# A group-major layout and a bias added on eviction in the results stage of a small-experts layer

**Profiler page.** One profiled execution on the slowest core, in us unless ns is written; L12 is line 12 of the kernel. 1 busy time (PEld: TensorE's weight loads), 2 busy tenths in 40 slices (PEclk: granted clock), 3 DMA queues, 4 the chain that ended last, 5 costly groups with the idle time before them and its releaser, 6 DMA issues.

```text
span 3143.4 us, 44229 instructions
## 1 busy us (share of the span) xinstructions
PE 2801.5 (89%) x16984; PEld 2299.6 (73%) x16984; DVE 1721.5 (55%) x3224; ACT 741.0 (24%) x1316; POOL 668.7 (21%) x809
## 2 busy tenths in 40 slices
PE   6999967678889974999999999999999999999970
PEld 4777745556646643888898898898898898888960
DVE  4555468666737556635635535545445446346348
ACT  2333323321122220312312212212222122123110
POOL 1110010000023213123223233233242222222111
PEclk9999988899988977999999999999999999999995
DMA  4000002521011161312413323323223213123145
GB/s 164 4 3 3 1 4 42 96 43 29 13 51 46 57 234 41 101 38 49 106 25 68 87 37 74 77 43 79 64 45 88 53 44 98 37 44 98 34 118 214
DMA packets 288334, 200.32 MB, mean 64 GB/s; under 512 B 154816, under 2 KB 222256, under 8 KB 288176
## 3 DMA queue, kind: packets, MB, share of 16 engines
q1 hardware_dynamic: 260848, 145.92, 16.6%
q0 software_dynamic: 21568, 41.97, 7.6%
q10 hardware_dynamic: 5760, 10.28, 0.9%
HBM read 143.04 MB, written 55.05 MB: 63 GB/s over the span
## 4 chain that ended last, share of the span: by engine, by line
PE 47%; DVE 7%; issue 2%; ACT 2%; DMA 1%; SPq 0%; POOL 0%; DVEq 0%; POOLq 0%
PE e_p_h L1852 8%; PE e_p_y L1869 8%; PE e_p_h L1854 8%; PE e_p_y L1871 8%; PE e_p_y L1870 8%; PE e_p_h L1853 8%; DVE e_w_tr L1693 1%; DVE e_w_l L1700 1%; DVE e_w_l L1699 1%; DMA e_w_raw<-in_L_ffn_fc_w 1%; ACT e_hid L1664 1%; ACT e_w_h L1642 1%; DVE e_hid_h L1722 1%; DVE e_stats L54 1%; DVE e_rows_tr L1706 0%
## 5 line engine op out<-in xcount | busy, mean ns | idle before, releaser
L1722 DVE CAST e_hid_h<-e_hid 128x384 fp32r<-128x384 f32 (+1 forms) x384 | 148.7, 387 | 748.3 <-PE e_p_y L1871 539.3
L1852 PE MATMUL e_p_h<-e_rows_h,e_w_h 128*128 128x384 f32 (+1 forms) x1536 | 545.6, 355 | 6.4 <-DVE e_rows_l L1820 4.0
L1854 PE MATMUL e_p_h<-e_rows_h,e_w_l 128*128 128x384 f32 (+1 forms) x1536 | 546.5, 356 | 0.0
L1853 PE MATMUL e_p_h<-e_rows_l,e_w_h 128*128 128x384 f32 (+1 forms) x1536 | 543.6, 354 | 0.0
L1869 PE MATMUL e_p_y<-e_w_h,e_hid_h 128*128 128x512 f32 x1280 | 506.6, 396 | 0.0
L1870 PE MATMUL e_p_y<-e_w_l,e_hid_h 128*128 128x512 f32 x1280 | 505.1, 395 | 0.0
L1871 PE MATMUL e_p_y<-e_w_h,e_hid_l 128*128 128x512 f32 x1280 | 505.1, 395 | 0.0
L1591 POOL DMA_INDIRECT e_got<-normed_rows,e_index x304 | 311.3, 1024 | 82.0 <-issue 76.9
L1852 PEld LDWEIGHTS e_p_h<-e_rows_h,e_w_h 128*128 128x128 f32 x1536 | 288.9, 188 | 42.8 <-DVE e_w_l L1700 5.8
L1853 PEld LDWEIGHTS e_p_h<-e_rows_l,e_w_h 128*128 128x128 f32 x1536 | 288.7, 188 | 31.1
L1586 POOL TENSOR_TENSOR e_pool_gap<-ones 128x1 f32<-128x1 f32 x184 | 49.8, 273 | 1210.0 <-DVE e_y L1740 811.4
(11 more groups left out here) (303 smaller groups left out, 3759.6 us busy)
## 6 DMA issues: line engine op xcount, KB each, us to landing
e_w_raw<-in_L_ffn_fc_w SPq DMA_DIRECT2D x512, 64.0 KB, 2.1
e_w_raw<-in_L_ffn_fc_w SPq DMA_DIRECT2D x128, 256.0 KB
x_resident<-in_x SPq DMA_DIRECT2D x8, 1024.0 KB, 5.1
f_w<-in_L_ffn_W SPq DMA_DIRECT2D x32, 256.0 KB, 4.4
s_w<-in_L_ffn_W SPq DMA_DIRECT2D x32, 256.0 KB, 3.7
x_rows<-x_resident SPq DMA_DIRECT2D x8, 1024.0 KB, 4.3
normed_rows<-r_xn SPq DMA_DIRECT2D x8, 1024.0 KB, 4.5
sum_rows<-r_xn SPq DMA_DIRECT2D x8, 1024.0 KB, 6.6
```

Of the source, the lines that this page charges most:

```text
L1722: nc.vector.tensor_copy(hid_h[:, bank, 0:w], hid[:, 0:w]).then_inc(s_hh, 1)
L1852: mm(o, hi, rows_h[:, b, cols], start=b == 0, stop=False)
L1853: mm(o, hi, rows_l[:, b, cols], start=False, stop=False)
L1854: last = mm(o, lo, rows_h[:, b, cols], start=False, stop=b == DC - 1)
```

**Starting point.**

| what | value |
|---|---|
| median of three runs | 3145.81 us |
| the profiled execution, its own time | 3145.22 us |
| its span in the trace | 3143.4 us |
| mean granted TensorE clock | 0.942 of full speed |
| TensorE busy | 2801.5 us, 89% |
| VectorE busy | 1721.5 us, 55% |
| ScalarE busy | 741.0 us, 24% |
| second stage of the small experts | 499 to 615 us of the span |
| third stage of the small experts | 616 to 871 us of the span |

**Reference program.**

```python
logits = jnp.einsum('bntd,des->bntes', grouped, Wc) + bc + tie
perm = (logits == jnp.max(logits, axis=-3, keepdims=True)).astype(x.dtype)
permuted = jnp.einsum('bntd,bntes->bnesd', grouped, perm)
inner = jax.nn.relu(jnp.einsum('bnesd,esdf->bnesf', permuted, W1) + b1)
result_permuted = jnp.einsum('bnesf,esdf->bnesd', inner, W2) + b2
result = jnp.einsum('bnesd,bntes->bntd', result_permuted, perm)
x = x + jnp.tanh(g_ffn[0]) * result
```

**Modification.** In the third stage `rows` changes from expert-major, `[P, ES, N]`, to group-major, `[P, N, ES]`. The experts of a set are assigned to ways as 4 q + x where they were 4 x + q, in both stages, so that four neighbouring experts lie in one bank with their results interleaved. The banks become a ring of six. Evictions add b2, which is turned once to `b2_t`: three of the four ways in one instruction on VectorE, the fourth in four instructions on ScalarE. The turned results are then copied by ScalarE. The loops over chunks are unrolled, the first weights of the next chunk are turned ahead of the last combining, each W2 load becomes four loads, and the load of b1 becomes eight.

```diff
@@ groups_inner @@
-            sp.dma_start(b1_n[:], a["L0_ffn_b1"].rearrange("(a q) f -> a (q f)", q=4)).then_inc(s_b, 16)
+            for j in range(SETS):
+                sp.dma_start(b1_n[4 * j:4 * j + 4, :].rearrange("a (q f) -> a q f", q=4),
+                             a["L0_ffn_b1"][NPS * j:NPS * (j + 1), :].rearrange("(q a) f -> a q f", q=4)).then_inc(s_b, 16)
...
-                    for e in range(NPS):
-                        r = slice(F * (e % 4), F * (e % 4) + F)
-                        last = mm(p_a[r, j, e // 4 * N:(e // 4 + 1) * N], w[:, j % WB, e, :], rows[:, NPS * j + e, :],
-                                  start=True, stop=True)
+                    for x in range(4):
+                        for q in range(4):
+                            r, e = slice(F * q, F * q + F), 4 * q + x
+                            last = mm(p_a[r, j, x * N:(x + 1) * N], w[:, j % WB, e, :], rows[:, NPS * j + e, :],
+                                      start=True, stop=True)
@@ groups_results @@
-        rows = sb("rows", [P, ES, N])
+        rows = sb("rows", [P, N, ES])
+        def bank(n, q):
+            return (WAYS * n + q) % RING
+        def by_neighbours(c, j, q):
+            n = SETS * c + j
+            e = NPS * j + QUAD * q
+            return rows[:, :, e:e + QUAD], p_w[:, bank(n, q), :].rearrange("p (n a) -> p n a", a=QUAD), e
 SyncE, W2 loads
-                    sp.dma_start(w[:, j % WB], a["L0_ffn_W2"][NPS * j:NPS * (j + 1), bass.ds(c * P, P), :]
-                                 .rearrange("e p f -> p e f")).then_inc(s_w[j % WB], 16)
+                for x in range(QUAD):
+                    sp.dma_start(w[:, j % WB, x], a["L0_ffn_W2"][NPS * j + x:NPS * (j + 1):QUAD, c * P:(c + 1) * P, :]
+                                 .rearrange("q p f -> p q f")).then_inc(s_w[j % WB], 16)
 ScalarE
-                    for q in range(2):
-                        copy(rows[:, NPS * j + q:NPS * (j + 1):4, :], p_w[:, q, :].rearrange("p (a n) -> p a n", a=QPS), s_w2e[q])
+                    to, src, e = by_neighbours(c, j, 1)
+                    for x in range(QUAD):
+                        last = nc.scalar.activation(to[:, :, x], src[:, :, x], ACT.Identity, scale=1.0, bias=b2_t[:, c, e + x:e + x + 1])
+                    last.then_inc(s_w2e[1], 1)
+                for t in range(NT):
+                    m = NT * c + t
+                    act.wait_ge(s_rt, m + 1)
+                    if m >= 2:
+                        act.wait_ge(s_o, m - 1)
+                    nc.scalar.activation(res[:, t % 2].rearrange("e g d -> e (g d)"), p_a[:, t % 2, :], ACT.Copy).then_inc(s_rte, 1)
 VectorE
-                    for q in range(2, 4):
-                        nc.vector.tensor_copy(rows[:, NPS * j + q:NPS * (j + 1):4, :],
-                                              p_w[:, q, :].rearrange("p (a n) -> p a n", a=QPS)).then_inc(s_w2e[q], 1)
+                    for q in (0, 2, 3):
+                        to, src, e = by_neighbours(c, j, q)
+                        nc.vector.tensor_tensor(to, src, b2_t[:, c, e:e + QUAD].unsqueeze(1).broadcast_to([P, N, QUAD]),
+                                                ALU.add).then_inc(s_w2e[q], 1)
-                    nc.vector.tensor_tensor(res[:, t % 2], p_a[:, t % 2, :].rearrange("e (g d) -> e g d", g=GPT),
-                                            b2[:, bass.ds(c * P, P)].unsqueeze(1).broadcast_to([ES, GPT, P]),
-                                            ALU.add).then_inc(s_rte, 1)
 TensorE, products of a set
-                    for q in range(4):
-                        pe.wait_ge(s_w2e[q], n)
-                            last = mm(p_w[:, q, e * N:(e + 1) * N], w2_t[r, j % 2, e, :], k.inner[r, QPS * j + e, :],
+                for q in range(WAYS):
+                    before, way = bank_before(n, q)
+                    if before >= 0:
+                        pe.wait_ge(s_w2e[way], before + 1)
+                        last = mm(p_w[:, bank(n, q), :].rearrange("p (n a) -> p n a", a=QUAD)[:, :, x], w2_t[r, n % 2, x, :],
+                                  k.inner[r, QUAD * j + x, :], start=True, stop=True)
 TensorE, turning of a tile
-                        last = nc.tensor.transpose(p_a[:, t % 2, g * P:(g + 1) * P], rows[:, :, group_at(t, g)], k.ident[:])
+                    last = nc.tensor.transpose(p_a[:, t % 2, g * P:(g + 1) * P], rows[:, group_at(t, g), :], k.ident[:])
 TensorE, order
-            with pe.Fori(0, DC) as c:
+            pe.wait_ge(s_b, 16)
+            for c in range(DC):
+                last = nc.tensor.transpose(p_a[:, 1, c * P:(c + 1) * P], b2[:, c * P:(c + 1) * P], k.ident[:])
+            last.then_inc(s_bt, 1)
...
+                    if t + 1 < NT:
+                        turn(c, t + 1)
+                    elif c + 1 < DC:
+                        pe.wait_ge(s_rte, NT * c + NT - 1)
+                        weights(SETS * (c + 1))
+                    combined(c, t)
```

More of the change, by code:

```diff
@@ L703, in _ @@
             mm = nc.tensor.matmul
-            pe.wait_ge(s_b, 16)
+            pe.wait_ge(s_b, 16 * SETS)
             nc.tensor.transpose(p_a[:, 0, 0:QUADS], b1_n[:], k.ident[0:QUADS, 0:QUADS]).then_inc(s_b1t, 1)
@@ L725, in _ @@
                     pe.wait_ge(s_w[j % WB], 16 * (SETS // WB * c + j // WB + 1))
-                    for e in range(NPS):
-                        r = slice(F * (e % 4), F * (e % 4) + F)
-                        last = mm(p_a[r, j, e // 4 * N:(e // 4 + 1) * N], w[:, j % WB, e, :], rows[:, NPS * j + e, :],
-                                  start=True, stop=True)
+                    for x in range(4):
[3 more added lines that the diff above has]
+                                      start=True, stop=True)
                     last.then_inc(s_w1, 1)
 def groups_results(nc, k, a):
+    QUAD, WAYS, RING = 4, 4, 6
     with ExitStack() as cx:
@@ L739, in groups_results, with bank_before, combined_bank @@
         sem = lambda n: nc.alloc_semaphore("s_" + n)
-        rows = sb("rows", [P, ES, N])
-        w = sb("w", [P, WB, NPS, F])
-        w2_t = sb("w2_t", [P, 2, QPS, P])
-        res, b2 = sb("res", [ES, 2, GPT, P]), sb("b2", [ES, D])
+        rows = sb("rows", [P, N, ES])
+        w = sb("w", [P, WB, QUAD, WAYS, F])
+        w2_t = sb("w2_t", [P, 2, QUAD, P])
+        res, b2, b2_t = sb("res", [ES, 2, GPT, P]), sb("b2", [ES, D]), sb("b2_t", [P, DC, ES])
         p_a = ps("p_a", [P, 2, 512])
[L745 to L748, removed]
+        p_w = ps("p_w", [P, RING, 512])
+        s_b, s_bt, s_b2, s_w = sem("bias"), sem("bias_transposed"), sem("bias_copied"), [sem("w%d" % n) for n in range(WB)]
+        s_wt, s_wte, s_w2, s_w2e = sem("w2_transposed"), sem("w2_copied"), sem("second"), [sem("second_copied_%d" % q) for q in range(WAYS)]
         s_rt, s_rte, s_o, s_res = sem("result_transposed"), sem("result_copied"), sem("combined"), sem("res")
         block = cx.enter_context(nc.Block())
+        def bank(n, q):
+            return (WAYS * n + q) % RING
+        def bank_before(n, q):
+            m = WAYS * n + q - RING
+            return m // WAYS, m % WAYS
+        def combined_bank(c, t):
+            return bank(SETS * (c + 1) + 1, t % 2)
+        def by_neighbours(c, j, q):
+            n = SETS * c + j
+            e = NPS * j + QUAD * q
+            return rows[:, :, e:e + QUAD], p_w[:, bank(n, q), :].rearrange("p (n a) -> p n a", a=QUAD), e
         @block.sync
@@ L754, in _ @@
             sp.dma_start(b2[:], a["L0_ffn_b2"]).then_inc(s_b, 16)
-            with sp.Fori(0, DC) as c:
-                for j in range(SETS):
-                    sp.wait_ge(s_wt, SETS * c + (j - WB + 1 if j >= WB else 0))
-                    sp.dma_start(w[:, j % WB], a["L0_ffn_W2"][NPS * j:NPS * (j + 1), bass.ds(c * P, P), :]
-                                 .rearrange("e p f -> p e f")).then_inc(s_w[j % WB], 16)
+            for n in range(SETS * DC):
+                c, j = n // SETS, n % SETS
+                if n >= WB:
+                    sp.wait_ge(s_wt, n - WB + 1)
+                for x in range(QUAD):
+                    sp.dma_start(w[:, j % WB, x], a["L0_ffn_W2"][NPS * j + x:NPS * (j + 1):QUAD, c * P:(c + 1) * P, :]
+                                 .rearrange("q p f -> p q f")).then_inc(s_w[j % WB], 16)
@@ L761, in _, with weights @@
         @block.scalar
         def _(act):
[L763 to L770, removed]
+            def weights(n):
+                act.wait_ge(s_wt, n + 1)
+                if n >= 2:
+                    act.wait_ge(s_w2, n - 1)
+                nc.scalar.activation(w2_t[:, n % 2].rearrange("p a d -> p (a d)"), p_a[:, n % 2, :], ACT.Copy).then_inc(s_wte, 1)
@@ L771, in _ @@
+            act.wait_ge(s_bt, 1)
+            nc.scalar.activation(b2_t[:].rearrange("p c e -> p (c e)"), p_a[:, 1, :], ACT.Copy).then_inc(s_b2, 1)
+            act.wait_ge(s_b2, 1)
+            weights(0)
+            for c in range(DC):
                 for j in range(SETS):
+                    n = SETS * c + j
```

(119 more changed lines are left out.)

**After the run.** Run time went down by 0.71%.

The changed kernel takes 3128.89 us (median of seven runs, 3126.66 to 3135.30) against 3151.33 us (median of seven) of the kernel before. The ratio is 0.9929, 95% interval 0.991 to 0.9947: faster by 0.7%, some 22 us. The prediction was 3103 us, 3080 to 3128: right in sign, the gain nearly twice too large (42 us against 22), and the time lies just outside the range. It started from 3145.8 us, the median of three runs; seven runs put the kernel before 5.5 us higher, and counted from there it would have said 3109 us. The profiled execution took 3135.30 us, its span is 3133.6 us, its mean granted clock 0.935.

The account below looks back on a forecast made before the run. The prediction took TensorE to bound the tile loop, in the results stage, where time won is won whole. Its terms: 3145.8 - 41 (tiles) - 4 (borders) + 3 (bias loads, b2) = 3104 us; predicted 3103, range 3080 to 3128.

Parts of the forecast that it names:

- the stride of the weight loads is the cause: Tile loop: turnings load columns 512 bytes apart; as neighbours, four loads take 0.42 us instead of 0.66, as for W2.
- the tile falls from 1.14 to about 0.83 us, 41 us in all: Tile loop, bound by TensorE: 0.31 to 0.33 us saved per tile, 128 times, about 41 us.
- the chain turning, copy, combining: Tile loop: 0.66 + 0.60 + 0.3 us, for two tiles in flight, said to allow a tile of 0.83 us.
- The turned results' move from VectorE to ScalarE: Tile loop: the add on VectorE becomes a copy on ScalarE of 0.6 us, a term of the 0.83 us chain.
- all 128 tiles gain alike: Tile loop: the saving of 0.31 to 0.33 us was counted 128 times, once for every tile.
- the sets (16 experts each, eight to a chunk) stay as they are: Set loop, 32 sets: ScalarE's four pieces take 1.2 to 1.5 us; between 5 us won and 7 lost, taken as 0.
- unrolling and turning the next weights early give 3 to 4 us at the borders between chunks: Three borders between chunks: about 1 us hidden at each, 3 to 4 us won.
- more bias loads and the turning of b2 cost 3 us: Seven more bias loads at the gather's start, and b2's turning: about 3 us lost.

**Why the prediction had the sign right and the gain nearly twice too large.**

The change made the kernel 22 us faster (3151.3 to 3128.9 us, ratio 0.991 to 0.9947), and its cause is one thing: the turnings in the tile loop now load 128 neighbouring columns as weights instead of columns 512 bytes apart. With the columns 512 bytes apart again and all the rest of the change kept, the kernel took 3151.2 us, a ratio of 1.000 to the kernel before, and a tile took 1.14 us again instead of 0.94. (A tile is 128 tokens of one chunk: four turnings, then the combining products.) Some 2 us of that return are not the weight loads: VectorE's evictions in the sets became slower by the same edit.

- **That the stride of the weight loads is the cause: right.** Four loads went from 0.66 to 0.42 us. The prediction took the second number from the turnings of W2 in the kernel before, of the same shape and with neighbouring columns, and it came out to the hundredth. The Trainium skill, "SBUF — State Buffer", section "Door 1: The DMA port swizzle", tells of lines of 16 bytes in SBUF and a penalty for each access that crosses to a new one; the 0.24 us agree with it in sign.
- **That the tile falls from 1.14 to about 0.83 us, 41 us in all: wrong, and this is the step that failed.** The prediction split the old tile into a turning slot of 0.78 and a combining slot of 0.36 us, and then put the bare load time, 0.42 us, in place of the whole turning slot, which made the tile about 0.8. But the slot of 0.78 held the loads, 0.66, and 0.12 us behind them. That rest did not shrink, it grew to 0.16: the new slot is 0.58 us, the tile 0.94, the saving 0.20 instead of 0.31 us, and less than the 0.24 that the loads saved. With each turning issued twice the tile grew by 0.44 us, with each combining issued twice by 0.22 us; what is left of 0.94, 0.28 us, is paid for the two changes between the batches. The tiles and their borders together won 26.9 us in the two traces, against 41 + 4 forecast.
- **That the chain turning, copy, combining bounds the tile at 0.83 us: not the bound.** Its own terms, 0.66 + 0.60 + 0.3 us for two tiles in flight, give 0.78 and not 0.83. With ScalarE's copy cut from 0.60 to 0.38 us the tile stayed at 0.94 us. What set it was TensorE's own work: the shorter copy took nothing from the tile, and each batch that was doubled added the time of its own instructions.
- **The turned results' move from VectorE to ScalarE, which the prediction had in its chain: it does not matter.** With the copy on VectorE the kernel took 3129.1 us and the tile 0.94 us.
- **That all 128 tiles gain alike: nearly.** One to four tiles at the start of each chunk run at half clock, as before the change, and gain almost nothing there: 1.67 us before, 1.63 after.
- **That the sets (16 experts each, eight to a chunk) stay as they are: right.** The bank that ScalarE empties in four pieces still holds back the next products: the pieces took 1.25 us together, the products started 0.15 us behind them, and a round of one set went from 2.67 to 2.63 us. The last evictions before the tiles are longer, and the sets of the last three chunks together took 1.3 us more.
- **That unrolling and turning the next weights early give 3 to 4 us at the borders between chunks: right.** From the last combining of a chunk to the first products of the next it took 2.03 us before and 0.94 after, 3 x 1.1 us.
- **That more bias loads and the turning of b2 cost 3 us: too much.** Counted from its first load, the second stage began its gather 1.5 us later but ended only 0.6 us later; turning b2 put off the first turning of W2 by 0.4 us.
- **What the prediction did not have: the clock of the first sets.** They ran at half clock in the profiled execution of the changed kernel (3.54 us a round), and the sets of the first chunk took 7.4 us longer than before; with the clock at 0.91, as before the change, they took 1.0 us longer, in the kernel with each combining issued twice. The two profiled spans differ by only 9.8 us: the tiles and borders won 26.9; the other sets lost 1.3, the first sets 7.4 and the loads and b2 1.0; and the code around these stages, which the change doesn't touch, took 7.4 us longer in this execution. Without the clock of the first sets and without that unchanged code the parts sum to about -24 us, near the -22 of the medians. Of the seven profiles of the changed kernel and its variants, three show half clock in the first sets (0.50) and four 0.84 to 0.91; the one profile before shows 0.91. Whether the change makes the low clock more likely stays open.

**What to carry to other kernels.**

When one part of a slot gets cheaper, take the difference of that part from the slot; don't put the part in the slot's place, for the rest of the slot stays. Here even the difference was a little high: the loads saved 0.24 us and the tile 0.20. On TensorE count a piece for the changes between two batches of products (here 0.28 us for two changes) besides the work of each. And look at the stride of what is loaded as weights before moving work between engines: here the layout was the whole gain, and the move of the copy to ScalarE nothing.

**What the runs showed of the hardware.**

- A turning of 128 columns in 32-bit floats cost 0.11 us as a further member of its batch when the columns were neighbours. At 512 bytes apart the load of four took 0.66 us, about 0.165 us each. The Trainium skill, "TensorE: Matmul & The Clock Gate", section "LDWEIGHTS (loading the stationary operand)", gives the load time as columns divided by 1.2 in ns, 107 ns for 128 columns: the neighbouring case agrees, the strided one takes half as long again.
- The gap in weight loads between a batch of combining products and the next turning is 0.20 us at full clock, and is there without a wait between them.
- Products that write each fourth column of PSUM took 1.17 us for 32, the same as with neighbouring columns.
- VectorE stored 512 results in runs of 16 bytes in 685 ns and as single elements 512 bytes apart in 1030 ns; ScalarE stored 128 single elements so, from each fourth column of PSUM, in 467 ns a record and 1.25 us for four, and as neighbours in 367 ns a record and 1.14 us for four.
